# Four steps of the steady tiles moved in the order, and the h maximum split in two halves of 1024 columns

**Profile.** The page is one execution under the profiler, slowest core; times in us unless marked ns, Lnnn a source line. Parts: engine busy times, 40 slices in busy tenths (PEclk is TensorE's granted clock), DMA queues, the critical chain, the costliest instruction groups (busy, mean ns, idle before and its releaser), DMA issues.

```text
span 1136.3 us, 17181 instructions
## 1 busy us (share of the span) xinstructions
PE 1076.3 (95%) x5370; PEld 480.5 (42%) x5370; DVE 1004.4 (88%) x2097; ACT 737.5 (65%) x955; POOL 502.0 (44%) x641
## 2 busy tenths in 40 slices
PE   6659999999999999999999999999999999999997
PEld 3314443444344444444444444444444444444443
DVE  4888988878889988888999998888999999999986
ACT  2988757767665677777665667776666556665543
POOL 1056544656544455455444454555443444443110
PEclk9779999999999999999999999999999999999999
DMA  9798554454345455355445444554555545454334
GB/s 349 227 260 159 103 111 84 90 124 112 74 117 121 106 108 115 85 104 115 105 100 110 109 110 95 103 117 93 103 112 116 110 95 112 110 109 93 76 69 98
DMA packets 355962, 133.79 MB, mean 118 GB/s; under 512 B 332448, under 2 KB 332960, under 8 KB 355360
## 3 DMA queue, kind: packets, MB, share of 16 engines
q1 hardware_dynamic: 355872, 132.70, 53.0%
HBM read 34.08 MB, written 16.78 MB: 45 GB/s over the span
## 4 chain that ended last, share of the span: by engine, by line
DVE 30%; PE 15%; issue 12%; ACT 9%; POOL 4%; DMA 2%; SPq 0%; ACTq 0%; DVEq 0%; POOLq 0%
PE ps L1327 8%; DVE hm L1036 4%; DVE bns L1018 3%; DVE FF L1032 3%; DVE FF L1085 3%; ACT FF L818 3%; DVE hm L1040 2%; DVE xr L1024 2%; DVE xr L1104 2%; PE ps L1346 2%; DMA FF<-FF 2%; PE ps L1266 2%; PE ps L1267 2%; POOL rs L653 2%; PE ps L1269 2%
## 5 line engine op out<-in xcount | busy, mean ns | idle before, releaser
L1327 PE MATMUL ps<-wgT,FF 128*128 128x512 bf16 x1024 | 263.2, 379 | 5.0 <-DMA FF<-FF 2.5
L827 ACT ACTIVATE FF<-FF,c 128x1024 int16<-128x1024 f32 x128 | 141.1, 1140 | 191.2 <-DVE c L1045 185.7
L1327 PE MATMUL ps<-wW,FF 128*128 128x512 bf16 x1024 | 262.8, 379 | 1.0 <-DVE FF L1032 1.0
L1346 PE MATMUL ps<-wW,FF 128*128 128x512 bf16 x1024 | 231.4, 379 | 6.0 <-DMA FF<-FF 4.9
L1032 DVE TENSOR_TENSOR FF<-FF,ps 128x512 f32<-128x512 f32 x256 | 172.6, 678 | 42.5 <-ACT FF L818 34.3
L818 ACT ACTIVATE FF<-ps,sgu 128x512 f32<-128x512 f32 x256 | 172.7, 677 | 39.0 <-PE ps L1327 38.1
L1346 PEld LDWEIGHTS ps<-wW,FF 128*128 128x128 bf16 x1024 | 99.7, 98 | 128.3 <-issue 8.1
L1327 PEld LDWEIGHTS ps<-wgT,FF 128*128 128x128 bf16 x1024 | 97.1, 98 | 133.2 <-DMA FF<-FF 16.0
L1327 PEld LDWEIGHTS ps<-wW,FF 128*128 128x128 bf16 x1024 | 99.7, 98 | 123.1 <-DVE FF L1032 4.3
L679 POOL TENSOR_TENSOR AT<-AT,rd 128x512 f32<-128x512 f32 x64 | 67.6, 1057 | 169.5 <-DVE rd L1077 165.5
L1036 DVE TENSOR_REDUCE hm<-FF 128x1 f32<-128x1536 f32 x64 | 111.6, 1743 | 0.3
(11 more groups left out here) (142 smaller groups left out, 1725.7 us busy)
## 6 DMA issues: line engine op xcount, KB each, us to landing
xr<-in_x SPq DMA_DIRECT2D x64, 256.0 KB, 2.8
out<-xr SPq DMA_DIRECT2D x64, 256.0 KB, 2.0
FF<-in_L_ffn_w_gate SPq DMA_DIRECT2D x4, 1024.0 KB, 13.4
wW<-in_L_ffn_w_up SPq DMA_DIRECT2D x4, 1024.0 KB, 14.2
FF<-in_L_ffn_w_down SPq DMA_DIRECT2D x4, 1024.0 KB, 6.2
FF<-FF SPq DMA_TRANSPOSE x192, 3.2
MV<-in_L_xattn_Wq SPq DMA_DIRECT2D x1, 1024.0 KB, 5.7
MV<-in_L_xattn_Wo SPq DMA_DIRECT2D x1, 1024.0 KB, 12.2
```

The lines of the kernel that those rows point to most:

```text
L827: eng.activation(q16h[:, 1024 * z:1024 * z + 1024], h[:, t % 2, 1024 * z:1024 * z + 1024], ACT.Copy, scale=c2[:, t % W:t % W + 1]).then_in ...
L1327: mm = eng.matmul(bank[n % 2][:, :].rearrange("p (o f) -> p o f", o=4), qxT[:, i % 2, k, :], w[:, 4 * f:4 * f + 4, k, :], start=(k == 0), ...
L1346: mm = eng.matmul(y_bank(i)[:, :], hT[:, i % 2, c, :], wdT[:, c, :], start=(c == 0), stop=(c == 15))
```

**Old kernel.**

| | before |
|---|---|
| time, median of 3 | 1135.85 us (1134.17 to 1138.48) |
| the profiled execution | 1138.09 us, span 1136.3 us |
| TensorE busy (PE) | 1076.3 us, 95% |
| VectorE busy (DVE) | 1004.4 us, 88% |
| ScalarE busy (ACT) | 737.5 us, 65% |
| GpSimd busy (POOL) | 502.0 us, 44% |
| mean granted clock of TensorE | 0.986 |

**Task.**

```python
x = x + xattn(layernorm(x), ctx)     # x: 8 x 1024 x 512, ctx: 8 x 64 x 384, 8 heads of 64
x = x + ffn(layernorm(x))
# xattn: q = x Wq, k = ctx Wk, v = ctx Wv; softmax(q k^T / 8) v; out Wo + bo
# ffn:   bitlinear(silu(bitlinear(x, w_gate)) * bitlinear(x, w_up), w_down), 512 -> 2048 -> 512
# bitlinear: weights rounded to -1, 0, 1 by their mean |w|; activations rounded to
#            round(x * 127 / max|x| of the row), then multiplied, then scaled back
```

**Modification.**

`NUDGE` moves pieces by a fraction of a step: the bias addition (`add_bo`, from .41 to .735), the sum of exponentials (`e_sum`, from .6 to .75) and the high halves of p (`p_hi`, from .72 to .92). In GpSimd's order `add_bo` then stands behind `p_norm` (.7) and `p_lo` (.73) instead of ahead of them; in VectorE's order `e_sum` stands behind `mult` 2 (.65) and `copy_x` (.7) instead of ahead of them; in ScalarE's order `p_hi` stands behind `silu` 3 (.9) instead of ahead of it. The maximum over |h| of a row, taken as 1536 and 512 columns, is taken as 1024 and 1024, and its first part moves from .71 to .62, between `x_scale` (.5) and `mult` 2, since it needs two blocks of h and no longer three.

```diff
-        NUDGE = {}
+        NUDGE = {"add_bo": 0.325, "e_sum": 0.150, "p_hi": 0.200}
...
             def h_part(i):
-                eng.wait_ge(v_h, 4 * i + 3)
-                eng.tensor_reduce(hm[:, 0:1], h[:, i % 2, 0:1536], AX_X, ALU.max, apply_absolute_value=True)
+                eng.wait_ge(v_h, 4 * i + 2)
+                eng.tensor_reduce(hm[:, 0:1], h[:, i % 2, 0:1024], AX_X, ALU.max, apply_absolute_value=True)
 
             def h_max(i):
                 eng.wait_ge(v_h, 4 * i + 4)
-                link(eng.tensor_reduce(hm[:, 1:2], h[:, i % 2, 1536:2048], AX_X, ALU.max, apply_absolute_value=True))
+                link(eng.tensor_reduce(hm[:, 1:2], h[:, i % 2, 1024:2048], AX_X, ALU.max, apply_absolute_value=True))
...
-                    put(at(s, .71), h_part, i)
+                    put(at(s, .62), h_part, i)
```

**Outcome.** Run time stayed within half a per cent, down by 0.25%.

The kernel after takes 1133.56 us (median; 1129.75 to 1136.86), the kernel before 1136.79 us when timed beside it. The ratio is 0.9975, 95% interval 0.9963 to 0.9986: faster by a quarter of a per cent, where 0.9% had been forecast.

A forecast was written before the change was run, and what follows sets the result against it. TensorE was taken to bind at 72 x 0.216 = 15.6 us a tile. Saving 33 steady tiles without jobs x 0.26 us = 8.6 us, and perhaps 1 us in tiles with jobs, gave 1126 us, range 1118 to 1135.

The forecast's parts named there:

- the gain in plain tiles: Steady tiles without folding jobs: moving the bias addition frees about 1 us a tile on VectorE; TensorE gains 0.26 us.
- TensorE's gap of 0.26 us: Ahead of the next tile's first gate matmul, TensorE loses 0.26 us a tile waiting for the transposed quantized x, a DMA.
- perhaps 1 us in tiles with jobs, where TensorE was already full: In tiles with folding jobs TensorE has no gap to close, so the change saves perhaps 1 us there.
- the larger second part ... off the path: Second h maximum, now 1024 columns: some 0.5 us longer to quant_h, at no cost since down comes much later.
- the way to slower: Moved bias addition stretches VectorE's short scalings or next tile's start; net 0.4 us a tile, 1150 us; chance of slower 0.08.
- 33 plain tiles of 0.26 us: The main saving: TensorE's 0.26 us regained in each of 33 steady tiles without folding jobs, 8.6 us.

**Why the prediction missed.**

The forecast was 1126 us, with a range of 1118 to 1135; the kernel took 1133.56, 0.25% below before. Plain tiles are those without folding jobs; in the 16 steady tiles with jobs the engines also fold the weights of batch entries to come.

**The main cause.** Moving the sum of exponentials later made p_lo on GpSimd (the low halves of p) run beside the maximum of the two partial h maxima on VectorE, an operation of one number a row, which then took 0.64 us instead of 0.16. In tiles with jobs it stands in a loop through VectorE, ScalarE and GpSimd that sets their pace, and they rose from 16.95 to 17.31 us and from 16.67 to 17.03. With that one operation written as a reduction, and nothing else changed, it took 0.15 us, those tiles 16.84 and 16.55, and the kernel 1123.72 us, beside 1134.9 for the kernel before: 1.0% less, about what had been forecast for the whole change. The moved sum also takes some 1 us of that loop itself, as it now stands behind the third product of silu and up (mult 2); with the split maximum alone, where it stands ahead of that product, those tiles reach 16.42 us. This second price is read from the rows; no run moved the sum alone.

**Right: the gain in plain tiles.** The forecast was that the bias addition held x_scale (VectorE's subtraction ahead of the quantization of x) for about 1 us, that the quantized x would be turned earlier, and that TensorE's gap of 0.26 us would close. x_scale fell from 1.53 to 0.48 us, and tiles from 15.82 to 15.54 us, which is 72 matmuls of 0.216. Here the Trainium skill ("SBUF — State Buffer", section "Who interferes with whom") says that tensor_scalar can run in a mode that takes the port pair VectorE shares with GpSimd, and that the later one then blocks for the whole instruction. The trace agrees: x_scale started at 615.36 beside an addition begun at 615.34, and ended behind it. Either part of the change was enough for this: with the bias addition moved alone, and with the split maximum alone, plain tiles also took 15.54 us.

**Wrong: "perhaps 1 us in tiles with jobs, where TensorE was already full".** This step failed. TensorE wasn't what set those tiles: with the split maximum alone they run at 16.42 us, TensorE busy all through, while before they took 16.95. The trace of the kernel before shows it in such a tile, where the fold's matmuls wait for final (L1024), VectorE's last operation on a tile:

```profile
429.50 0.85 PE L1254 MATMUL ps<-khl,wqT 64*128 64x128 f16 x24 [0.45 <-DVE xr L1024]
```

A loop set those tiles: the scale that comes out of the maximum of h, then on ScalarE the quantization of h, silu and the fold's copies, with the fold's subtraction on GpSimd between these copies, then the stretch from the second product of silu and up (mult 1) to the maximum of h again, on VectorE in the kernel after and partly held by ScalarE's next silu before. TensorE's busy share of 98% (395 to 531 us, before) hid it, and the timelines that the prediction was worked out from are of a plain tile. Each operation that moved had a second price there.

**Wrong: "the larger second part ... off the path".** What follows the second maximum is off the path in plain tiles only. In tiles with jobs the quantization of h is a link of the loop: ScalarE stood idle for 2.04 us until its scale came. The larger part in itself (0.52 us there) was paid for, as the first maximum left that stretch: with the split alone the kernel took 1125.51 us.

**Half right: the way to slower.** It named a GpSimd operation that stretches what follows the second maximum, but took the bias addition for it. It was p_lo, and in plain tiles the same 0.65 us is hidden by TensorE. The bias addition's move had a price too: GpSimd's fold subtraction now starts beside x_scale in tiles with jobs (1.40 us for 0.48). By itself, on the kernel before, that move gained nothing: 1133.67 us beside 1134.9, with tiles with jobs at 17.40, since the cast of the quantized x (copy_x) then came beside another GpSimd operation and took 0.76 us for 0.29. In the whole change the longer x_scale is paid out of a wait of 0.87 us for silu; without the bias addition's move the tiles with jobs stayed at 17.30 and the kernel took 1142.6 us.

**The sum.** The forecast counted 33 plain tiles of 0.26 us, 8.6 us. The trace has 26 steady ones, and 33 only with the seven of the end, which lost 1.1 us. The 26 brought 11.2 us: 7.3 by the closed gap (0.28 each), the rest in the tiles behind each stretch with jobs, where VectorE makes up what it is behind TensorE. The tiles with jobs, put down for 1 us of gain, took 5.9 back. That the time still lies within the range is no merit of the reasoning, which had no loss in tiles with jobs.

**What to carry to other kernels.**

Before a saving is counted, look at each kind of tile by its own chain of waits: an engine 98% busy in a stretch can still be waiting for a loop through the others, and what is free in one kind of tile is paid for in another. A move in one engine's order also moves what it releases on the others; ask beside which operations those will then run, down to those of one number a row. Where a chain of waits has time that it puts to no wait (0.62 us here, ahead of the fold's subtraction), the engines' own timelines can show the tighter way. Parts of a change are worth measuring apart: here one of them did nearly three times what the whole did, and another nothing by itself.

**What the runs showed of the hardware that was not expected.**

An elementwise operation of 128x1 on VectorE with both inputs in SBUF waited for a GpSimd operation of 128x512 to end (0.64 us instead of 0.16, ending within 0.02 us of it), while a reduction of 128x2 at the same place took 0.15 us. The Trainium skill ("SBUF — State Buffer", section "Who interferes with whom") says that a VectorE instruction with two SBUF inputs contends with a GpSimd instruction that reads SBUF, and that tensor_reduce never contends on trn2; both agree with these rows. A tensor_scalar of 128x1 just behind it (L1042) took 0.21 us while GpSimd's bias addition ran (624.64 to 625.91 in the kernel after), no longer than in the kernel before without it. Rows of the kernel after:

```profile
624.05 0.65 DVE L1041 TENSOR_TENSOR am<-hm 128x1 f32<-128x1 f32 x1
624.73 0.21 DVE L1042 TENSOR_SCALAR t<-am,sgu 128x1 f32<-128x1 f32 x1
```

The wait also goes the other way: where x_scale began first, the fold's subtraction on GpSimd took 1.33 us instead of 1.16 (without the bias addition's move, at 437.47, with x_scale begun at 437.30).
